# Top-k search with keys in threshold rows, wide output products and batch 0 in halves

## What was changed

Every partition now holds one threshold (its number modulo 16) and a row of 256 keys (128 in the process search), made by transposing keys that were repeated 16 times. A comparison with an accumulated sum gives one count per partition, and the TensorE product with the 17-column digit matrix sums those of equal threshold; column 17 sums all. The high half of the key is used as a 16-bit number taken straight from the value's bits. The output units come as rows: eight matmuls of 256 columns, whose weights are the aggregate placed in 16 columns of a zero matrix, in place of 16 matmuls of one column. Batch 0's pattern products take the first half of the tokens for all patterns and then the second, starting after four turned tiles. The order of work between the passes changes too.

```diff
+        HALVES = [(0, q, h) for h in range(2) for q in range(NQ)] + [(1, q, h) for q in range(NQ) for h in range(2)]
+        for i in range(4):
+            BEHIND[2 + i].append(("turn", 4 + i))
+        for i in range(TB):
+            BEHIND[9 + i].append(("warp", TB + i))
+            BEHIND[19 + i].append(("turn", TB + i))
+        WITHIN[33].append(("spread", 0, IN))
+        BEHIND[33].append(("low", 0, IN))
+        for n in range(PASSES):
+            WITHIN[34 + n].append(("hop", 0, IN, n))
...
             def out_gelu(b):
                 act.wait_ge(oa_mm, b + 1)
-                nc.scalar.activation(oact[:, b, :], TP[b][:, 48:48 + NQ], ACT.Gelu).then_inc(oa_act, 1)
+                nc.scalar.activation(keyrow[:, b, 0, :], HIGH[b][:, 0:LANE], ACT.Gelu).then_inc(oa_act, 1)
+                act.wait_ge(oa_act, 2 * b + 1)
+                words = keyrow[:, b, 0, :].bitcast(I16)
+                nc.scalar.activation(seekrow[:, b, :], bass.AP(tensor=words.tensor, offset=words.offset + 1, ap=[words.ap[0], [2, LANE]]),
+                                     ACT.Abs, bias=middle[:, 0:1]).then_inc(oa_act, 1)
...
-            for t in range(TB):
+            for t in range(4):
                 turn_x5(t)
...
+            def turn_keys(b, s):
+                for part, bank in enumerate((HIGH[b], LOW[b])):
+                    pe.wait_ge(hop_in[b], hop_at(s, part))
+                    for c in range(LANE * WIDE[s] // WIDE[IN] // P):
+                        last = nc.tensor.transpose(bank[:, P * c:P * c + P], keyrow[:, b, part, P * c:P * c + P], ident[:, :])
+                    last.then_inc(hop_mm[b], 1)
...
-                    nc.tensor.matmul(TP[b][:, 0:RAD], ones_h[:, :], cnt[:, b, :], start=True, stop=True).then_inc(hop_mm[b], 1)
+                v = cnt[:, b:b + 1]
+                nc.tensor.matmul(TP[b][:, 0:RAD + 1], bass.AP(tensor=v.tensor, offset=v.offset, ap=[v.ap[0], [0, P]]), digit[:, :],
+                                 start=True, stop=True).then_inc(hop_mm[b], 1)
...
-            def out_product(b, part, of):
+            def out_product(b, g0, g1):
                 pe.wait_ge(agg_ok, b + 1)
-                for q in range(NQ // of * part, NQ // of * (part + 1)):
-                    last = nc.tensor.matmul(TP[b][:, 48 + q:49 + q], owT[:, P * q:P * q + P], agg[:, b:b + 1], start=True, stop=True)
+                for g in range(g0, g1):
+                    last = nc.tensor.matmul(HIGH[b][:, 0:LANE], agg[:, b, P - RAD - RAD * g:2 * P - RAD - RAD * g], owT[:, LANE * g:LANE * g + LANE],
+                                            start=g == 0, stop=g == LANES - 1)
...
-            output(0, 0, 1)
-            chosen(1, 0)
-            output(0, 1, 2)
-            chosen(1, 1)
-            output(0, 2, 4)
-            for n in range(4):
-                out_product(1, n, 4)
-                if n < 3:
-                    output(0, 4 + n, 5 + n)
-            output(0, 7, 10)
+            chosen(1, 0, NP_)
+            output(0, 0, 2)
+            out_product(1, 0, LANES)
+            output(0, 2, 6)
             for n in range(PASSES):
                 hop(1, OUT, n)
-                if n < 3:
-                    output(0, 10 + 2 * n, 12 + 2 * n)
+                if n == 0:
+                    out_columns(1)
+                    output(0, 6, 7)
+                elif n < 4:
+                    output(0, 5 + 2 * n, 7 + 2 * n)
+                elif n < 7:
+                    output(0, 9 + n, 10 + n)
                 else:
-                    stay_warm(2, M[4])
...
                 norm(5, 2 * b, warped)
-                norm(5, 2 * b + 1, warped)
+                norm_sums(5, 2 * b + 1, warped)
                 apply(5, 2 * b)
+                norm_moments(5, 2 * b + 1)
                 apply(5, 2 * b + 1)
...
             def count(b, s, n):
-                tick(V.scalar_tensor_tensor(out=above[:, b, :, 0:w], in0=bass.AP(tensor=v.tensor, offset=v.offset, ap=[v.ap[0], [0, RAD], v.ap[1]]),
-                                            scalar=floor[:, b, n, 0:1],
-                                            in1=bass.AP(tensor=m.tensor, offset=m.offset, ap=[m.ap[0], m.ap[1], [0, w]]),
-                                            op0=ALU.subtract, op1=ALU.is_ge))
-                settle()
-                with nc.allow_low_precision("counts of at most 16"):
-                    V.tensor_reduce(cnt[:, b, :], above[:, b, :, 0:w], AX.X, ALU.add).then_inc(hop_in[b], 1)
+                with nc.allow_low_precision("counts of at most 256"):
+                    V.tensor_scalar(above[:, b, 0:lane], row, floor[:, b, n, 0:1], 0.0, ALU.is_ge, ALU.add, accum_out=cnt[:, b:b + 1]).then_inc(hop_in[b], 1)
```

More of the change, by code:

```diff
@@ L301, in decoder @@
         assert NOUT == NIN
-        STEPS = [RAD ** (3 - n) * 65536 for n in range(4)] + [RAD ** (3 - n) for n in range(4)]
+        STEPS = [float(RAD) ** (3 - n) for n in range(4)] + [float(RAD) ** (-1 - n) for n in range(4)]
         IN, PROC, OUT = range(3)
@@ L307, in decoder, with hop_at, count_at, ties_at @@
         TAKEN = (KIN, KPROC, KOUT)
-        BEHIND = {u: [] for u in range(2 * B * NQ)}
[L311 to L316, removed]
+        HIGH, LOW = [M[2 + 2 * b] for b in range(B)], [M[3 + 2 * b] for b in range(B)]
+        ROW_BANKS = ((0, 1, 2, 3), (3, 2, 0, 1))
+        def hop_at(s, n):
+            return (0, PASSES + 3, 2 * PASSES + 6)[s] + n + 1
+        def count_at(s, n):
+            return hop_at(s, n if s == OUT else 2 + n)
+        def ties_at(s):
+            return count_at(s, PASSES)
+        HALVES = [(0, q, h) for h in range(2) for q in range(NQ)] + [(1, q, h) for q in range(NQ) for h in range(2)]
+        BEHIND = {u: [] for u in range(2 * B * NQ)}
+        WITHIN = {u: [] for u in range(2 * B * NQ)}
+        for i in range(4):
[7 more added lines that the diff above has]
+            WITHIN[34 + n].append(("hop", 0, IN, n))
+        WITHIN[42].append(("ties", 0, IN))
         BEHIND[42].append(("row", 0))
@@ L319, in decoder @@
         BEHIND[55].append(("most", 0))
-        for n in range(PASSES):
-            BEHIND[56 + n].append(("hop", 0, PROC, n))
+        WITHIN[56].append(("spread", 0, PROC))
+        BEHIND[56].append(("low", 0, PROC))
+        for n in range(PASSES - 1):
+            WITHIN[57 + n].append(("hop", 0, PROC, n))
         def summed6(t):
@@ L653, in _ @@
             walk_back(act, keep_in_row(nc.scalar.copy, 0), 0)
-            for t in range(TB):
+            nc.scalar.activation(aah[0:HF, 0:1], aah[0:HF, 0:1], ACT.Gelu)
+            for t in range(4):
                 x_copy(TP_X5, 1, t)
             def row_copies(b):
-                for j in range(4):
-                    act.wait_ge(row_mm, 4 * b + j + 1)
+                for i, j in enumerate(ROW_BANKS[b]):
+                    act.wait_ge(row_mm, 4 * b + i + 1)
                     nc.scalar.copy(krow[:, 512 * j:512 * j + 512], M[2 + j]).then_inc(row_sb, 1)
@@ L1015, in behind, with chosen @@
                     warp(job[1])
+                elif job[0] == "spread":
+                    turn_keys(*job[1:])
                 elif job[0] == "hop":
                     hop(*job[1:])
+                elif job[0] == "ties":
+                    ties_hop(*job[1:])
                 elif job[0] == "row":
-                    make_row(job[1], range(4))
+                    make_row(job[1], ROW_BANKS[job[1]])
                 elif job[0] == "most":
                     most(job[1])
-            def chosen(b, part):
+            def chosen(b, r0, r1):
                 pe.wait_ge(wt_ok, b + 1)
[L1026 to L1030, removed]
+                if r0 == 0:
+                    nc.tensor.matmul(TP[b][:, 36:36 + NP_], ones[:, :], wt[:, b, :], start=True, stop=True).then_inc(tot_mm, 1)
+                for r in range(r0, r1):
+                    last = nc.tensor.matmul(HIGH[b][:, LANE:LANE + 1], pv[:, r, :], wt[:, b, r:r + 1], start=r == 0, stop=r == NP_ - 1)
+                if r1 == NP_:
                     last.then_inc(tot_mm, 1)
@@ L1043, in process_columns @@
                     last = nc.tensor.matmul(M[1][:, r:r + 1], prow[0:1, P * r:P * r + P], ones[0:1, 0:1], start=True, stop=True)
-                last.then_inc(pt_mm, 1)
+                last.then_inc(pr_mm, 1)
             def stay_warm(n, bank):
@@ L1048, in stay_warm, with out_columns @@
                     nc.tensor.matmul(bank[:, 0:D], ones[:, :], ipT[:, 0, 0:D], start=True, stop=True)
-            def out_product(b, part, of):
+            LANES = P // RAD
+            def out_product(b, g0, g1):
                 pe.wait_ge(agg_ok, b + 1)
-                for q in range(NQ // of * part, NQ // of * (part + 1)):
-                    last = nc.tensor.matmul(TP[b][:, 48 + q:49 + q], owT[:, P * q:P * q + P], agg[:, b:b + 1], start=True, stop=True)
-                if part == of - 1:
+                for g in range(g0, g1):
```

(113 more changed lines are left out.)

243 lines of the change are left out of this document (150 added, 93 removed).

## The program it belongs to

```python
input_acts = gelu(jnp.einsum('bsd,nd->bsn', x, input_patterns))
input_acts_seq = input_acts.mean(axis=1)
top_input_acts, top_input_idx = jax.lax.top_k(input_acts_seq, k_input)
input_repr = jnp.zeros((B, n_input), x.dtype).at[brow, top_input_idx].set(top_input_acts)
process_acts = gelu(jnp.einsum('bn,pn->bp', input_repr, process_input_weights))
top_process_acts, top_process_idx = jax.lax.top_k(process_acts, k_process)
selected_process_values = process_values[top_process_idx]
process_weights = jax.nn.softmax(top_process_acts, axis=-1)
aggregated_value = jnp.einsum('bk,bkd->bd', process_weights, selected_process_values)
output_acts_seq = gelu(jnp.einsum('bd,od->bo', aggregated_value, output_input_weights))
top_output_acts, top_output_idx = jax.lax.top_k(output_acts_seq, k_output)
selected_output_patterns = output_patterns[top_output_idx]
out_per_seq = jnp.einsum('bk,bkm->bm', top_output_acts, selected_output_patterns)
output = jnp.broadcast_to(out_per_seq[:, None, :], (B, S, d_model))
# and after it: x = _layernorm(x + output)
```

## The kernel as it stood

| | |
|---|---|
| median of 3 runs | 777.9 us (777.42 to 779.45) |
| profiled execution | 776.66 us, span 774.7 us |
| mean granted TensorE clock | 0.854 |
| PE busy | 584.8 us (75%) |
| DVE busy | 515.2 us (67%) |
| ACT busy | 221.2 us (29%) |
| POOL busy | 77.7 us (10%) |

### Profiler output for the unedited kernel

The page is one execution under the profiler, slowest core; times in us unless marked ns, Lnnn a source line. Parts: engine busy times, 40 slices in busy tenths (PEclk is TensorE's granted clock), DMA queues, the critical chain, the costliest instruction groups (busy, mean ns, idle before and its releaser), DMA issues.

```text
span 774.7 us, 7792 instructions
## 1 busy us (share of the span) xinstructions
PE 584.8 (75%) x2102; PEld 329.5 (43%) x2103; DVE 515.2 (67%) x1633; ACT 221.2 (29%) x555; POOL 77.7 (10%) x134
## 2 busy tenths in 40 slices
PE   7996898898899999978600000279999999998982
PEld 4333776665344444433200000255454454573762
DVE  2976958859267989884089979847150357559466
ACT  1764143422333333326400000111423343311003
POOL 1000111001000100005500000111030000000034
PEclk9999999799999999988955555559999999859787
DMA  9800000000000000000381229000048017000003
GB/s 305 280 1 1 0 1 1 0 1 1 0 1 0 0 1 0 1 0 17 70 179 28 28 44 272 1 2 0 0 178 312 0 66 314 0 1 0 1 0 109
DMA packets 31854, 42.97 MB, mean 55 GB/s; under 512 B 13932, under 2 KB 27552, under 8 KB 29508
## 3 DMA queue, kind: packets, MB, share of 16 engines
q1 hardware_dynamic: 31500, 41.63, 17.6%
q10 hardware_dynamic: 312, 0.85, 0.4%
HBM read 35.58 MB, written 6.90 MB: 55 GB/s over the span
## 4 chain that ended last, share of the span: by engine, by line
PE 50%; DVE 35%; issue 8%; ACT 3%; DMA 2%; POOL 0%; SPq 0%; ACTq 0%; DVEq 0%; POOLq 0%
PE PS L720 32%; DVE Rw L1426 4%; DVE stat L1162 4%; DVE acc L1399 3%; DVE Rw L1422 2%; PE PS L933 2%; PE PS L924 2%; DVE X L1191 2%; PE PS L1054 2%; DVE pr L1395 2%; PE PS L1063 1%; PE PS L928 1%; DVE cmax L1243 1%; DVE above L1580 1%; PE PS L749 1%
## 5 line engine op out<-in xcount | busy, mean ns | idle before, releaser
L720 PE MATMUL PS<-XT,gateT 128*128 128x512 f32 x288 | 124.3, 592 | 0.8 <-ACT Vh L621 0.8
L720 PE MATMUL PS<-XT 128*128 128x512 f32 x256 | 113.0, 598 | 0.6 <-ACT XT L548 0.6
L933 PE MATMUL PS<-iotaf,ones 1*128 x52 | 15.0, 355 | 121.1 <-DVE Zi L1505 111.7
L720 PEld LDWEIGHTS PS<-XT,gateT 128*128 128x128 f32 x288 | 54.4, 190 | 68.5 <-issue 68.5
L720 PEld LDWEIGHTS PS<-XT 128*128 128x128 f32 x256 | 47.0, 190 | 55.5 <-issue 55.3
L626 ACT ACTIVATE gs<-PS 128x512 f32<-128x512 f32 x72 | 43.0, 597 | 87.9 <-PE PS L720 84.6
L473 POOL TENSOR_TENSOR rstd<-ve,nhalf 128x4 f32<-128x4 f32 x24 | 29.5, 1228 | 383.4 <-DVE ve L1167 383.4
L933 PEld LDWEIGHTS PS<-iotaf,ones 1*128 1x128 f32 x52 | 12.9, 306 | 123.9 <-issue 123.9
L683 ACT ACTIVATE PS<-PS 128x512 f32<-128x512 f32 x64 | 37.2, 582 | 75.1 <-PE PS L720 75.1
L1395 DVE TENSOR_TENSOR pr<-gs,Vh 128x512 f32<-128x512 f32 x64 | 43.6, 686 | 16.9 <-ACT gs L626 16.9
L548 ACT COPY XT<-PS 128x256 f32<-128x256 f32 x80 | 27.0, 373 | 71.2 <-PE PS L713 70.8
(11 more groups left out here) (259 smaller groups left out, 1003.0 us busy)
## 6 DMA issues: line engine op xcount, KB each, us to landing
pwt_sb<-fn_process_input_weights SPq DMA_DIRECT2D x13, 1024.0 KB, 8.0
procT<-_process_input_weights_t SPq DMA_DIRECT2D x1, 3072.0 KB, 23.2
gateT<-in_L_attn_gate_W_t SPq DMA_DIRECT2D x1, 2304.0 KB, 11.2
XT<-in_x_t SPq DMA_DIRECT2D x4, 512.0 KB, 7.4
X<-in_x SPq DMA_DIRECT2D x1, 2048.0 KB, 14.0
XT<-n_L_ffn_input_patterns_t SPq DMA_DIRECT2D x1, 2048.0 KB, 13.6
op<-in_L_ffn_output_patterns SPq DMA_DIRECT2D x1, 2048.0 KB, 16.0
out<-X SPq DMA_DIRECT2D x4, 512.0 KB, 3.0
```

Source lines behind the costliest of these rows:

```text
L720: last = nc.tensor.matmul(dst, a, b_, start=i == 0, stop=i == len(parts) - 1)
L933: last = nc.tensor.matmul(KB[:, r:r + 1], ones[0:1, :], iotaf[:, bass.ds(z, 1)], start=True, stop=True)
```

## Forecast, written ahead of the run

TensorE's pattern products were taken to bound 543.5 to 668 us, then the sum of alternating search passes and TensorE work. Terms -2 -2 -2.5 -2.5 -6 +1 = -14 gave 764.0 us, range 756.5 to 770.5.

## On the chip

Change in run time: -3.2%.

The new kernel takes 752.7 us (median of 4 runs, 750.9 to 753.7), beside 778.5 for the kernel before: a ratio of 0.968 with a 95% interval of 0.964 to 0.971. The profiled executions have spans of 750.8 and 774.7 us.

What follows compares the result with a forecast made beforehand.

Steps and rivals of the forecast that it cites:

- a quarter of its worth (4.5 us): Search passes without the 0.42 us reduction: -2 in the last search, -2.5 in the interleaved ones, nothing within the product stream.
- last search: Final eight passes: each falls from 1.55 to about 1.3 us, -2; leftover output rows delay the first passes, +1.
- start of the products, net: Batch 0's pattern products: start some 4 us earlier after four tiles, less returning turns and key turning (about 0.8); net -2.
- input search of batch 1: TensorE, busy for all of 680 to 690 at clock 0.50: cheaper output product and fewer fillers, -2.5.
- rows and process products of batch 1: Rows and second process, between batch 1's input search and the interleaved searches: stay as they were, 0.
- interleaved searches: Fourteen passes of batch 1's process search and batch 0's output search: bound by DVE, -2.5.
- weights to first output count of batch 1: Batch 1's output product: two output rows ahead instead of ten, keys from ScalarE in two steps, not six DVE steps: -6.
- last norms: The norms at the kernel's end: stay as they were, 0.
- Direction: Whole kernel: faster at 0.96, within 0.3% at 0.02, slower at 0.02.
- 4.4 to 8.9 us for 6.8: Output product in batch 1's input search: eight 256-column products, 0.55 us each at full clock, 1.1 at half, replace 16 one-column.
- filler or output work of 1.11 us a pass then bounds: Last search: TensorE's work sets the pass once the reduction goes, at about 1.3 us instead of 1.55.
- the 4.4 of the lower bound: Output product at full clock: eight products of 256 columns at 0.55 us each, priced by the filler's two in 1.11.

## Review

### Why the prediction was wrong

**The main cause of the gain is the reduction that each search pass lost, and the forecast gave it a quarter of its worth (4.5 us).** Before, a pass was a comparison on VectorE (0.48 us, or 0.60 beside GpSimd's adds), a reduction to counts (0.42 us), a small TensorE product and a VectorE step. The new comparison returns its count itself. The forecast was 764.0, a gain of 14; measured were 752.7, a gain of 25.8. With a reduction of 0.42 us put back in every pass (0.29 in the process searches) and all else left new, the kernel took 770.4 us. Its seven runs lie between 768.9 and 773.9, those of the new kernel between 750.9 and 753.7. Taken out of the otherwise new kernel, that one step is worth 17.7 us of the 25.8.

With fillers added on top, so that TensorE rests less, the kernel with the reduction still took 767.4 us, and its last search 14.6 us at full clock where it takes 10.8 without the reduction. By the stretches of the traces about 11 us are the reduction's own time in the chain VectorE, TensorE, VectorE. About 6 more lie in stretches where TensorE's clock was lower, two of which hold no pass at all. This second part is argued and not shown in full: 1.7 us of it, in the stretch from the weights to the first output count, also appeared in the run with the old start, which has no reduction put back.

The wider output product and the new order, put into the kernel before without the rest, gave 5.4 us together (772.7 against 778.1), and the old start put back cost 2.7. With the 17.7 that happens to make 25.8, but the shares interact: the width alone gave 9.6, the order alone 3.1.

The parts below are stretches of the two traces, cut at the same events: the input search runs from the mean over the tokens to the kept inputs, the last search from its first count to the kept outputs.

| part | forecast | measured |
|---|---|---|
| start of the products, net | -2 | -4.3 in the trace, -2.7 by the run with the old start |
| input search of batch 1 | -2.5 | -9.1 |
| rows and process products of batch 1 | 0 | +0.7 |
| interleaved searches | -2.5 | -1.2 |
| weights to first output count of batch 1 | -6 | -8.3 |
| last search | -2 + 1 | -4.0 |
| last norms | 0 | +1.6 |

- **Direction: right.** The products start earlier, the passes of the late searches are shorter, the output rows moved out of the way of the output product. Each is seen at its place.
- **Input search of batch 1: the term that failed most, by 6.6 us.** The forecast priced the output product that runs within this search at 4.4 to 8.9 us for 6.8, and a few fillers less, and put the shorter passes at nothing there because TensorE was busy for all of the stretch. TensorE was busy because it ran at 0.56 of its clock. A pass there took 2.78 us, of which 1.71 were four one-column products and 1.0 a filler at half clock:

```profile
683.25 1.85 PE L1054 MATMUL PS<-agg,owT 128*128 128x1 f32 x8
683.44 0.17 DVE L1593 SCALAR_TENSOR_TENSOR reach<-PS,floor 128x16 f32<-128x16 f32 x1 [1.62 <-PE PS L1000]
...
684.96 1.20 PE L1048 MATMUL PS<-XT,ones 128*128 128x256 f32 x2
...
686.21 0.17 DVE L1593 SCALAR_TENSOR_TENSOR reach<-PS,floor 128x16 f32<-128x16 f32 x1 [1.62 <-PE PS L1000]
```

  In the new kernel the clock of the stretch is 0.87, most passes take 1.0 to 1.2 us, and the lost reduction counts. The steps of the 9.1 us, from run to run: the wide product and the new order in the kernel before, 22.3 to 17.5; the rest of the new kernel but with the reduction, 16.3; without it, 13.2. A busy engine at half clock is no bound that a forecast may keep.
- **Last search: -4.0 for a net -1.** The step "filler or output work of 1.11 us a pass then bounds" was wrong. The row of 1.11 us for four matmul instructions ends with the tail of the last one. Sixteen like them in the new output product took 3.62 us, so each holds TensorE for about 0.22, and two output rows for 0.88. That hides beneath the 1.0 us that VectorE and the small product take, and the rows left over cost nothing. With the reduction back, the search took 15.0, 0.52 a pass more. The Trainium skill, "TensorE: Matmul & The Clock Gate", separates "Single matmul latency", which holds the drain through the array, from "Back-to-back issue gap". The trace agrees: 1.11 for four, 3.62 for sixteen.
- **Weights to first output count: -8.3 for -6.** The order was priced at the half clock of before (the order alone, at 0.58, gave 3.7). In the new kernel's trace the clock is 1.00, and eight products of 256 columns take 3.6 us, under the 4.4 of the lower bound, which held the tail eight times. The execution with the old start had 0.82 and 9.5 us in the same instructions, so some of this is where the clock's low spells fell.
- **Interleaved searches: -1.2 for -2.5.** The forecast forgot what a shorter VectorE chain does to the fillers. In the trace the passes shrink until a filler binds, and for 6.4 us it binds at half clock: one filler of 1.07 us a pass, 2.13 a pair, where VectorE alone had set 1.87 before. The timeline shows the filler and VectorE waiting behind it:

```profile
704.26 1.20 PE L1106 MATMUL PS<-XT,ones 128*128 128x256 f32 x2
...
704.45 0.18 DVE L1726 SCALAR_TENSOR_TENSOR reach<-PS,floor 128x17 f32<-128x17 f32 x1 [0.36 <-PE PS L1050]
```

- **Last norms: +1.6 for 0.** Two delays of nearly the same size run side by side here. The output rows of batch 0 finish later against the search, so GpSimd's eight adds (5.93 us from 727.68) now run into VectorE's output share. Its first step took 0.76 us for 0.35 and the other four 3.08 for 2.05, together 1.4 more. And TensorE's share of the same output took 6.61 us for 5.01, as part of it ran at half clock (mean granted clock 0.75 for 1.00). Before:

```profile
755.86 0.35 DVE L1667 TENSOR_SCALAR oshare<-op,kept 128x256 f32<-128x256 f32 x1
755.88 5.01 PE L1063 MATMUL PS<-op,kept 128*128 128x256 f32 x22 [0.47 <-DVE kept L1623]
756.25 2.05 DVE L1670 SCALAR_TENSOR_TENSOR oshare<-op,kept,oshare 128x256 f32<-128x256 f32 x4
```

  The new kernel:

```profile
727.68 5.93 POOL L559 TENSOR_TENSOR krow<-X,orow 128x256 f32<-128x256 f32 x8 [143.45 <-ACT orow L741]
...
730.54 0.76 DVE L1809 TENSOR_SCALAR oshare<-op,kept 128x256 f32<-128x256 f32 x1
730.56 6.61 PE L1131 MATMUL PS<-op,kept 128*128 128x256 f32 x22 [0.76 <-DVE kept L1764]
731.34 3.08 DVE L1812 SCALAR_TENSOR_TENSOR oshare<-op,kept,oshare 128x256 f32<-128x256 f32 x4
...
737.64 0.37 ACT L741 COPY orow<-PS 128x256 f32<-128x256 f32 x1 [10.04 <-PE PS L1224]
738.18 1.42 DVE L1827 TENSOR_TENSOR res<-orow,X 128x256 f32<-128x256 f32 x4
```

  The next step (738.18) needs both: TensorE's sum was ready at 738.01, VectorE was free at 738.18, so without either delay alone most of the 1.6 us would have stayed. In the kernel with the reduction and the added fillers TensorE's share took 5.01 us again, and the tail was still 20.3 us for the 19.1 of before.
- **The range was too narrow.** Apart from the output product, its terms took the granted clock of the trace before as given, though the change altered the very work that the clock follows.

### What to carry to other kernels

Where two engines hand a small result back and forth, every step in the loop counts once per pass, and a step dropped there can be worth more than the rest of a large change: here 0.3 to 0.4 us in 48 passes, 32 of them outside the pattern products, were 17.7 us, about 11 of them by the step's own time. Before a busy engine is taken for a bound, look at its granted clock and at the time per instruction of a long row, since a row of two or four carries its tail. Fillers that were sized for the old pass have to be sized again: in the kernel with the reduction back, more of them raised the clock of the late stretches, but made the input search 1.2 us longer.

### What the runs showed of the hardware

- TensorE's granted clock fell to 0.50 while its matmul row stood at 10.00 busy of 10.00 us. What it did before and in that stretch were one-column products with full weight loads, and short fillers. With 128 equal columns per weight in place of one in the output product the kernel took 9.6 us less in all. The Trainium skill, "TensorE: Matmul & The Clock Gate", section "What's actually happening", says that the gate follows how busy the array has been and knows two levels, 1.2 and 2.4 GHz. The stretches at 0.50 and 1.00 agree with the two levels.
- A low spell, once there, held for several microseconds against fillers that kept TensorE's matmul row busy without a gap: from about 700 to 706.4 us in the new kernel each two-instruction filler took 1.20 us, and 0.68 after it.
- GpSimd at work slowed VectorE's steps from SBUF: the same 128 x 256 multiply and add took 0.51 us alone and 0.77 beside GpSimd's adds.
